# VectorE's value weighing and the maxima chain of an edge softmax, put in another order

### What does this kernel compute?

```python
def transformer_conv(x, src, dst, edge_attr, p, heads, d):
    q, k, v = ...                                   # three projections of x, 8 heads of 32
    e = (edge_attr @ p['We']).reshape(-1, heads, d)
    kj, vj = k[src] + e, v[src] + e
    alpha = jnp.einsum('ehd,ehd->eh', q[dst], kj) / jnp.sqrt(jnp.asarray(d, x.dtype))
    m = jax.ops.segment_max(alpha, dst, num_segments=n)
    ex = jnp.exp(alpha - m[dst])
    denom = jax.ops.segment_sum(ex, dst, num_segments=n)
    w = ex / (denom[dst] + EPS)
    out = jax.ops.segment_sum(w[:, :, None] * vj, dst, num_segments=n)
    ...                                             # gate with the skip projection
h = transformer_conv three times; x = x + h; then x = x + mixture_of_experts(layernorm(x))
```

### What was edited?

In groups 0, 2 and 3 `weigh` comes ahead of `reduce_scores`; in group 1 it stays behind `maxima_4`. `maxima_1` moves from the end of group 3 into group 0 of the next batch, behind `edge_term`. On TensorE the turn of the scores, the product up, the product down and the subtraction each move one place later; in group 1 the half expansion and a clear now precede the subtraction.

```diff
--- before.py
+++ after.py
@@ -1087,18 +1087,18 @@
                         turn_G(quad(i + 1))
                         add_up(old, 0, banks)
                         clear_other(old, 0, banks)
+                        if i == 0:
+                            turn_scores(batch(-1))
+                        if i == 1:
+                            maxima_down(batch(-1))
                         add_up(old, 1, banks)
+                        expand_q(quad(i + 1), 0)
+                        clear_other(old, 1, banks)
                         if i == 1:
                             subtract_maxima(batch(-1))
-                        expand_q(quad(i + 1), 0)
+                        expand_q(quad(i + 1), 1)
                         if i == 0:
                             maxima_up(batch(-1))
-                        if i == QB - 1:
-                            turn_scores(batch(0))
-                        clear_other(old, 1, banks)
-                        expand_q(quad(i + 1), 1)
-                        if i == 0:
-                            maxima_down(batch(-1))
                         if i == 1:
                             factors(batch(-1))
 
@@ -1488,14 +1488,15 @@
                         if i == 1:
                             maxima_3(batch(-1))
                         edge_term(quad(i))
+                        if i == 0:
+                            maxima_1(batch(-1))
+                        if i != 1:
+                            weigh(quad(i - LQ))
                         reduce_scores(quad(i))
                         if i == 1:
                             maxima_4(batch(-1))
-                        weigh(quad(i - LQ))
-                        if i == 1:
+                            weigh(quad(i - LQ))
                             rescale(batch(-1))
-                        if i == QB - 1:
-                            maxima_1(batch(0))
 
                 edge_loop(dve, l, body)
 
```

### What does the profiler show before the change?

One profiled execution on the slowest core, in us unless ns is written; L12 is line 12 of the kernel. 1 busy time (PEld: TensorE's weight loads), 2 busy tenths in 40 slices (PEclk: granted clock), 3 DMA queues, 4 the chain that ended last, 5 costly groups with the idle time before them and its releaser, 6 DMA issues.

```text
span 5272.2 us, 109698 instructions
## 1 busy us (share of the span) xinstructions
PE 4584.4 (87%) x21815; PEld 3451.7 (65%) x21816; DVE 4190.1 (79%) x9994; ACT 2531.2 (48%) x6986; POOL 2824.1 (54%) x2940
## 2 busy tenths in 40 slices
PE   1979999999988889999999979799999999325998
PEld 1447777777774477777777744677777777224676
DVE  2549999999978789999999878799999999674344
ACT  0116666666650156666666510566666666332221
POOL 1127777777751177777777611677777776012111
PEclk9989999999999989999999989999999999557999
DMA  7458888888854388888888733788888887333321
GB/s 169 143 149 252 253 251 250 248 252 250 254 178 143 131 252 251 250 252 248 249 253 253 217 130 131 241 252 250 251 252 255 252 249 241 97 106 112 99 79 43
DMA packets 564106, 1079.10 MB, mean 205 GB/s; under 512 B 115447, under 2 KB 355891, under 8 KB 564016
## 3 DMA queue, kind: packets, MB, share of 16 engines
q0 software_dynamic: 246160, 805.26, 48.7%
q1 hardware_dynamic: 317856, 272.91, 17.5%
HBM read 957.81 MB, written 124.42 MB: 205 GB/s over the span
## 4 chain that ended last, share of the span: by engine, by line
DVE 31%; PE 31%; issue 21%; POOL 6%; DMA 6%; DVEq 2%; ACT 1%; SPq 1%; POOLq 0%; ACTq 0%
DVE s_W L1467 9%; PE psA L1078 8%; PE psQ L1022 6%; POOL s_ring L796 6%; PE psQ L994 5%; PE psQ L571 4%; DMA s_ring<-kv_dram,s_idxb 3%; PE psA L585 2%; PE psT L585 2%; DVE s_prod L1387 2%; DVE s_prod L1393 1%; DVE psA L1480 1%; DVE s_M L1444 1%; DVE s_F L1442 1%; DVE s_ring L1342 1%
## 5 line engine op out<-in xcount | busy, mean ns | idle before, releaser
L796 POOL DMA_INDIRECT s_ring<-kv_dram,s_idxb x2640 | 2565.6, 972 | 973.7 <-issue 791.9
L1078 PE MATMUL psA<-s_W,s_G 128*128 128x272 f32 x5280 | 1492.6, 408 | 100.5 <-DVE psA L1480 95.4
L1022 PE MATMUL psQ<-s_qring,s_OH 128*128 128x264 f32 x5280 | 1461.2, 402 | 57.6 <-DVE s_prod L1393 26.1
L1022 PEld LDWEIGHTS psQ<-s_qring,s_OH 128*128 128x128 f32 x5280 | 946.1, 193 | 210.4 <-issue 54.0
L1078 PEld LDWEIGHTS psA<-s_W,s_G 128*128 128x128 f32 x5280 | 905.2, 191 | 244.4 <-issue 139.7
L1387 DVE TENSOR_TENSOR s_prod<-psQ,s_ring 128x1024 f32<-128x1024 f32 x660 | 804.1, 1218 | 280.6 <-PE psQ L1022 128.7
L1467 DVE TENSOR_TENSOR s_W<-s_ring,s_PP 128x256 f32<-128x256 f32 x2640 | 944.7, 420 | 34.0 <-PE psA L1078 12.1
L853 ACT ACTIVATE s_G<-s_iota_r,s_ndl 128x128 f32<-128x128 f32 x2640 | 877.0, 391 | 10.7 <-PE psA L1002 10.7
L1402 DVE TENSOR_REDUCE s_alpha<-s_prod 128x32 f32<-128x1056 f32 x660 | 826.9, 1253 | 23.6
L906 ACT ACTIVATE s_acc<-psA x1320 | 518.4, 393 | 575.8 <-PE psA L1065 548.6
L868 ACT ACTIVATE s_OH<-psG 128x512 f32<-128x512 f32 x660 | 394.7, 598 | 610.2 <-PE psG L1011 604.0
(11 more groups left out here) (251 smaller groups left out, 4212.1 us busy)
## 6 DMA issues: line engine op xcount, KB each, us to landing
s_qring<-qx_dram SPq DMA_DIRECT2D x1320, 132.0 KB
s_ring<-kv_dram,s_idxb POOLq DMA_INDIRECT x2640
qx_dram<-s_ring POOLq DMA_DIRECT2D x75, 521.0 KB, 4.4
kv_dram<-s_ring POOLq DMA_DIRECT2D x75, 512.0 KB, 3.2
s_G<-qx_dram SPq DMA_DIRECT2D x75, 257.0 KB, 2.8
s_ring<-slots_dram SPq DMA_DIRECT2D x8, 2056.0 KB, 8.6
s_res<-res_dram SPq DMA_DIRECT2D x165, 64.5 KB
slots_dram<-s_zt POOLq DMA_DIRECT2D x4, 2064.0 KB, 27.4
```

Of the source, the lines that this page charges most:

```text
L796: pool.indirect_dma_start(kv[:, an.r, t, :], None, kv_dram, bass.IndirectOffsetOnAxis(ap=idxb[:, an.r, t:t + 1], axis=0)).then_inc(kv_in[a ...
L1022: last = pe.matmul(psQ[:, j, 0:QW], OH[:, j, :], qring[:, 2 * x.i + h, :], start=True, stop=True)
L1078: last = pe.matmul(here, G[:, q.r, q.i * J + j, :], W[:, q.half, j, :, :].rearrange("p h w -> p (h w)"), start=False, stop=True, skip_grou ...
```

### How long did it take before?

| what | value |
|---|---|
| median of 3 runs | 5267.0 us (5263.78 to 5281.55) |
| the profiled execution | 5273.96 us, its span 5272.2 us |
| TensorE busy | 4584.4 us, 87% of the span |
| VectorE busy | 4190.1 us, 79% |
| ScalarE busy | 2531.2 us, 48% |
| GpSimd busy | 2824.1 us, 54% |
| stretch 1900 to 3250 us: TensorE, VectorE busy | 1259.74 and 1210.33 of 1350 us |

### What was predicted before the run?

The prediction took the loop through the TensorE-VectorE chain to set each batch: 2.1 - 1.9 + 0.6 = 0.8 us a batch, over 165 batches 132 us, giving 5399 us; it predicted 5395 us, range 5310 to 5430.

### Faster or slower?

Change in run time: +3.1%.

| what | before | after |
|---|---|---|
| median of 4 runs | 5269.8 us | 5433.9 us (5431.75 to 5434.65) |
| ratio, 95% interval | | 1.0308 [1.0289, 1.0327] |
| the profiled execution's span | 5272.2 us | 5432.7 us |
| stretch 1900 to 3250 us: TensorE, VectorE busy | 1259.74, 1210.33 us | 1202.13, 1142.51 us |

The changed kernel is 3.1% slower, by 164 us. Spread over 165 batches (three layers of 55) that is 1.0 us a batch. Neither engine got more work (TensorE was busy 4584.4 us before and 4570.5 us after, VectorE 4190.1 and 4156.4 us); both stand idle more.

A forecast was written before the change was run, and what follows sets the result against it.

The forecast's parts named there:

- VectorE's wait for the exponentials: Added wait behind VectorE's sums, as the subtraction of the maxima stands behind half an expansion and a clear: some 0.6 us a batch.
- The batch is a loop through the chain: Steady edge loop: the next batch's sums start only after the rescale, so the TensorE-VectorE chain sets the batch's period.
- The first scans start 2.1 us later: Start of the chain: scores turned at about 2512.55 instead of 2509.93, first scans near 2512.8 instead of 2510.64.
- 1.9 us are saved from the first scans to the rescale: A group's scores and edge term (1.4 us, 0.2 us idle ahead) precede the scans; the 0.3 us rescale wait vanishes.
- Strongest way to the other side: Weighing ahead of the sums fills the slack, scans and exponentials arrive in time: 0.1 us a batch shorter, 5250 us; faster 0.12.
- both waits: The two new waits, 0.35 and 0.6 us a batch, that would go if scans and exponentials arrive in time.

### Why the prediction had the right cause and too low a time

The change makes the kernel 3.1% slower (5433.9 beside 5269.8 us), and the main cause is one product pair: TensorE subtracts the maxima behind a half expansion and a clear instead of ahead of them. With that pair alone put back into the changed kernel the time was 5300.1 us, so 134 of the 164 us go. With that pair alone moved in the kernel before, 108 us were lost. Two things then stand between the maxima and the subtraction. The half expansion and the clear take about 1.1 us themselves. And the half expansion overwrites banks that VectorE still reads for the edge term, which VectorE gets to only after the full scans that produce the maxima. In one batch of the changed kernel's trace the maxima were complete at 2523.98 and the subtraction started at 2525.62, 1.64 us later: 0.54 us of waiting for the edge term and 1.10 us of the half expansion and the clear. With the pair put back it started 0.06 us behind its maxima. In the kernel before with that pair alone moved, the wait for the edge term hardly grew (from 26.1 to 43.9 us in the whole run), so there it was mostly the 1.1 us that cost.

The prediction said 5395 us, between 5310 and 5430, and slower with a chance of 0.80. The direction and the mechanism came out; the time lies 4 us above the range. The step that failed is the size of one term, VectorE's wait for the exponentials: forecast at 0.6 us a batch, it measured 0.77 us as a wait and 0.81 us in what putting the pair back returned. Means below are over 161 batches of a trace. Two lines of VectorE's timeline of the kernel before, the rescale that opens the batch and the edge term behind the full scans, belong to these readings:

```profile
2501.79 0.45 DVE L1480 TENSOR_TENSOR psA<-psA,s_fB 128x272 f32 x1 [0.18 <-ACT s_fB L888]
...
2518.94 0.21 DVE L1393 TENSOR_TENSOR s_prod<-psQ,s_ewT 128x32 f32<-128x32 f32 x1
```

Point by point:

- *The batch is a loop through the chain, from one rescale to the next.* Borne out. What brings the exponentials earlier brings the whole kernel earlier (134 us with the subtraction put back), and a wait off the loop made no difference: with group 0's gathers cut to 16 rows, 60 waits for gathered keys went (145.5 to 81.5 us) and the kernel still took 5431.3 us.
- *The first scans start 2.1 us later.* Somewhat too low. From the end of a rescale to the first scans took 2510.64 - 2502.24 = 8.40 us before, and 2517.52 - 2506.56 = 10.96 us after, 2.6 us more in that batch, where gathered keys came late; the means are 8.47 and 10.83 us, 2.4 us more.
- *1.9 us are saved from the first scans to the rescale, because a group's scores no longer lie between and the rescale's own wait vanishes.* The rescale's wait did go, from 21.2 us in 85 waits to 1.6 us in 3. The start and this saving together were to cost 0.2 us a batch. With the subtraction put back the kernel took 5300.1 us beside 5278.2 us of the kernel before measured beside it, 22 us or 0.13 us a batch. The difference of the two terms held, but by luck: the saving, too, was larger than forecast. From the first scans to the rescale the mean fell from 12.39 us to 10.19 us with the subtraction put back, 2.2 us and not 1.9, so two terms that were each too small by 0.2 to 0.3 us cancelled. The 0.3 us counted for the rescale's own wait was one batch's; over the run it was 0.13 us a batch.
- *VectorE waits 0.6 us for the exponentials.* This is the mis-sized step. The wait is 126.7 us in 165 batches, 0.77 us each, and putting the subtraction back returned 134 us, 0.81 us a batch. The estimate took about 1.5 us from the edge term's end to the subtraction's end; in a batch of the changed kernel's trace the edge term ended at 2524.38 and the subtraction at 2526.32, 1.94 us later: 0.14 us until the half expansion started, 1.10 us for it and the clear, 0.70 us for the pair. The 1.1 us that it set against the kernel before runs from the edge term's start (2518.94 to 2520.03); from its end it is 0.88 us. The estimate also let the weights' product follow the subtraction's end by 0.65 us, but in the kernel before VectorE was busy in that interval; in the changed kernel the product came 0.47 us behind (2526.32 to 2526.79). So one part was 0.44 us too short and the other 0.18 us too long, and the wait came out too small. The shortfall of 0.2 us a batch between 0.6 and 0.81 is 33 us in 165 batches, most of the 39 us between 5395 and 5434.
- *Strongest way to the other side: weighing ahead of the sums fills the slack, both waits go, 5250 us.* It did not happen, but it had a true part. (Its 0.35 us for the wait at the first scans was not worked out from a row; measured were 29.5 us in 94 waits, 0.18 us a batch. Its own terms, 0.35 + 0.6 - 0.8, make 0.15 us and 5242 us.) With the chain moved and the values weighed behind the sums, the kernel took 5491.9 us, 58 us more than the changed kernel, so weighing ahead returns time: in group 0 it lets TensorE's add-up start earlier, and TensorE's product of the segments' ends, which the full scans need, stands behind that add-up. It did not shorten the two delays: from the rescale to the first scans the mean is 10.85 us with the weighing behind the sums and 10.83 us with it ahead, and the wait for the exponentials is 127.2 and 126.7 us. In the kernel before, where TensorE still turns the scores in group 3, weighing ahead alone costs 68 us (5346.5 us), since the sums that the turn needs come later.

What stays open: the split of the remaining 22 us between the chain's start and the weighing was not measured, and the halves' costs (68 and 214 us alone, 164 us together) are not a sum of independent terms.

### What carries over to other kernels?

When a step of a chain is moved on an engine that works in program order, look at what it now stands behind and what *that* waits for: here a half expansion and a clear brought 1.1 us of their own and, in the changed kernel, a wait of about 0.5 us for a later VectorE step, and cost 0.8 us in each of 165 batches. Size such a wait by following the loop from the slow step to its own next turn, counting each interval from the same end of the same instruction and not taking an interval in which the waiting engine was busy for a delay, and keep the waits that a move hides apart from those that it makes. A reordering that costs time alone may give time back beside another one, so measure the halves and the whole.

### What did the runs show of the hardware?

A gather's cost to GpSimd hardly falls with its rows. In the kernel with group 0's gathers cut from 128 rows to 16, such a gather took 0.83 to 0.85 us in three of the four that this GpSimd timeline shows, beside 0.95 us for most of the full ones (the last four lines):

```profile
2512.04 0.85 POOL L797 DMA_INDIRECT s_ring<-kv_dram,s_idxb  x1 [2.59 <-DVE s_W L1468]
2513.20 1.49 POOL L797 DMA_INDIRECT s_ring<-kv_dram,s_idxb  x1 [0.30 <-issue]
2515.00 0.83 POOL L797 DMA_INDIRECT s_ring<-kv_dram,s_idxb  x1 [0.30 <-issue]
2516.13 0.84 POOL L797 DMA_INDIRECT s_ring<-kv_dram,s_idxb  x1 [0.30 <-issue]
2517.28 0.97 POOL L797 DMA_INDIRECT s_ring<-kv_dram,s_idxb  x1 [0.30 <-issue]
2518.55 1.02 POOL L797 DMA_INDIRECT s_ring<-kv_dram,s_idxb  x1 [0.30 <-issue]
2519.88 0.95 POOL L797 DMA_INDIRECT s_ring<-kv_dram,s_idxb  x1 [0.30 <-issue]
2521.13 0.95 POOL L797 DMA_INDIRECT s_ring<-kv_dram,s_idxb  x1 [0.30 <-issue]
```

At a pitch of 1.25 us (2519.88 to 2521.13), with 0.30 us between them, sixteen full gathers fill 20 us of a batch of some 22 us, although the page of the changed kernel calls GpSimd 52% busy. The first line waited 2.59 us for VectorE's value weighing (`s_W`) to be done with the buffer. That a later weighing in group 1 makes the next batch's keys late fits this line and was not tested by itself; that the lateness costs next to nothing in the changed kernel is shown by the 5431.3 us with group 0's gathers cut, beside 5433.9 us.
